# Moving half of the next block's input transposes behind the logits of slot 6 in a two-layer cross-attention kernel

### What does this kernel compute?

```python
x = _L0_xattn_ref(x, ctx, ...)          # a small attention per batch element, its output is the next input
def _cross_attention(q_in, kv_in, wq, bq, wk, bk, wv, bv, wo, bo, bias_k, bias_v):
    qh = (q_in @ wq + bq).reshape(b, q_len, H, K)      # H = 16 heads, K = 128, D = 256
    kh = (kv_in @ wk + bk).reshape(b, t, H, K)
    vh = (kv_in @ wv + bv).reshape(b, t, H, K)
    kh = concatenate([kh, bias_k]); vh = concatenate([vh, bias_v])   # one more key
    weights = softmax(einsum('bqhk,bthk->bhqt', qh, kh) / sqrt(K))
    return einsum('bhqt,bthk->bqhk', weights, vh).reshape(b, q_len, H * K) @ wo + bo
x = x + _cross_attention(_layer_norm(x, ...), ctx, ...)    # layer 1
x = x + _cross_attention(_layer_norm(x, ...), ctx, ...)    # layer 2
x = x + gelu(_layer_norm(x, ...) @ w_fc1 + b_fc1) @ w_fc2 + b_fc2
```

### Which lines change?

The list `projections(U)` gets a fourth part, `early`. The first half X of the next block stays at the end of slot 5. The second half goes into slot 6: on TensorE between its logits and the output projection, on ScalarE ahead of the exponential, and on VectorE behind the subtraction of the maximum and ahead of the sum. The order of use of the two PSUM banks is kept, except where a bias product ("W", in slots 5 and 61) stands behind X at the end of slot 5, which now comes between the halves.

```diff
 def projections(U):
     n, ph = U // 2 + 1, U % 2
-    first, middle, end = [], [], []
+    early, first, middle, end = [], [], [], []
...
     if U % STEPS == 5:
-        at = 2 * (U // STEPS + 1)
-        end = end + [("X", at), ("X", at + 1)]
+        end = end + [("X", 2 * (U // STEPS + 1))]
+    if U % STEPS == 6:
+        early = [("X", 2 * (U // STEPS + 1) + 1)]
...
-    return first, middle, end
+    return early, first, middle, end
...
             def super_slot(U):
...
-                first, middle, end = projections(U)
+                early, first, middle, end = projections(U)
+                for use in early:
+                    evac(use)
                 e.wait_ge(S.sub_done, U + 1)
                 e.activation(s_sb[:], s_sb[:], ACT.Exp, scale=SCALE).then_inc(S.exp_done, 1)
...
                 e.tensor_tensor(s_sb[:].rearrange("p (a h) c -> p a h c", a=2), logits,
                                 four(mx).unsqueeze(3).to_broadcast([P, 2, HG, KEYS]), ALU.subtract).then_inc(S.sub_done, 1)
+                for use in early:
+                    evac(use)
                 e.wait_ge(S.exp_done, U + 1)
...
             for U in range(LAST):
-                first, middle, end = projections(U)
+                early, first, middle, end = projections(U)
                 logits(U)
+                for use in early:
+                    project(use)
                 if U > 0:
                     output(U - 1)
```

### What did one profiled run look like?

One profiled execution on the slowest core, in us unless ns is written; L12 is line 12 of the kernel. 1 busy time (PEld: TensorE's weight loads), 2 busy tenths in 40 slices (PEclk: granted clock), 3 DMA queues, 4 the chain that ended last, 5 costly groups with the idle time before them and its releaser, 6 DMA issues.

```text
span 2359.2 us, 41181 instructions
## 1 busy us (share of the span) xinstructions
PE 2305.7 (98%) x16907; PEld 1967.2 (83%) x16907; DVE 1404.5 (60%) x3019; ACT 1011.4 (43%) x1801; POOL 267.2 (11%) x341
## 2 busy tenths in 40 slices
PE   8998999999999999999999999999999999998999
PEld 6775788888888888888878888888888888887888
DVE  7996456565656565555565555555555555555554
ACT  6775343434333333344444334343434343434564
POOL 4443110000000000000231000000000000011111
PEclk9999999999999999999999999999999999999999
DMA  5321000000000000002210101010101010101221
GB/s 179 103 80 36 1 10 28 10 28 10 28 10 28 10 28 10 28 11 90 81 37 3 35 1 37 1 37 1 37 1 37 1 36 1 37 19 48 72 63 54
DMA packets 62756, 80.68 MB, mean 34 GB/s; under 512 B 4300, under 2 KB 53866, under 8 KB 62570
## 3 DMA queue, kind: packets, MB, share of 16 engines
q1 hardware_dynamic: 62570, 78.04, 10.2%
HBM read 61.25 MB, written 16.78 MB: 33 GB/s over the span
## 4 chain that ended last, share of the span: by engine, by line
PE 91%; issue 4%; DVE 3%; ACT 1%; POOL 1%; SPq 0%; DMA 0%; POOLq 0%; ACTq 0%
PE ps_pr L943 46%; PE ps_o L1047 15%; PE ps_c L1083 9%; PE ps_l L1031 5%; PE ps_o L1127 4%; PE ps_l L915 3%; PE ps_l L1065 2%; PE ps_o L935 1%; PE ps_c L925 1%; PE ps_pr L900 1%; PE ps_pr L904 1%; PE ps_pr L907 1%; PE ps_pr L991 0%; PE ps_pr L981 0%; POOL w_lo_o L447 0%
## 5 line engine op out<-in xcount | busy, mean ns | idle before, releaser
L830 DVE TENSOR_TENSOR cx_lo<-ps_c,cx_hi 128x512 fp32r<-128x512 f32 x256 | 177.1, 692 | 297.8 <-ACT cx_hi L603 297.8
L544 ACT ACTIVATE q_sb<-ps_pr,prm 128x512 f32<-128x512 f32 x256 | 176.3, 689 | 351.5 <-PE ps_pr L943 351.5
L588 ACT ACTIVATE s_sb<-s_sb 128x520 f32<-128x520 f32 x128 | 81.8, 639 | 555.0 <-DVE s_sb L800 555.0
L1047 PE MATMUL ps_o<-w_hi_o,cx_hi 128*128 128x256 f32 x1024 | 299.7, 293 | 5.5 <-POOL w_lo_o L447 5.5
L1047 PE MATMUL ps_o<-w_lo_o,cx_hi 128*128 128x256 f32 x1024 | 286.8, 280 | 0.0
L1047 PE MATMUL ps_o<-w_hi_o,cx_lo 128*128 128x256 f32 x1024 | 286.5, 280 | 0.0
L824 DVE COPY pt_sb<-ps_l 64x512 f32<-64x512 f32 x128 | 88.9, 695 | 331.7 <-PE ps_l L1065 331.7
L1083 PEld LDWEIGHTS ps_c<-pt_sb,v_sb 128*128 128x128 f32 x2048 | 249.6, 192 | 12.4 <-ACT pt_sb L593 1.7
L943 PE MATMUL ps_pr<-h_hi,w_hi_q 128*128 128x512 f32 x640 | 253.9, 397 | 0.0
L943 PE MATMUL ps_pr<-h_hi,w_lo_q 128*128 128x512 f32 x640 | 253.6, 396 | 0.0
L943 PE MATMUL ps_pr<-h_lo,w_hi_q 128*128 128x512 f32 x640 | 253.6, 396 | 0.0
(11 more groups left out here) (144 smaller groups left out, 4232.9 us busy)
## 6 DMA issues: line engine op xcount, KB each, us to landing
x_st<-x_scratch SPq DMA_DIRECT2D x41, 512.0 KB, 3.9
ct_st<-ctx_t SPq DMA_DIRECT2D x16, 512.0 KB, 4.9
x_scratch<-x_st SPq DMA_DIRECT2D x16, 512.0 KB, 2.9
w_raw_q<-weights SPq DMA_DIRECT2D x12, 512.0 KB, 4.3
z_x<-x SPq DMA_DIRECT2D x32, 128.0 KB, 2.2
z_s<-ctx SPq DMA_DIRECT2D x32, 128.0 KB, 2.2
x_scratch<-z_o SPq DMA_DIRECT2D x32, 128.0 KB, 1.8
w_raw_k<-weights SPq DMA_DIRECT2D x8, 512.0 KB, 5.6
```

The costliest lines, as they stand in the source:

```text
L544: e.activation(q_sb[:, place(idx), :], ps_pr[bank][:], ACT.Identity, bias=parameter(0, layer)[:, head:head + 1]).then_inc(S.q_ev, 1)
L588: e.activation(s_sb[:], s_sb[:], ACT.Exp, scale=SCALE).then_inc(S.exp_done, 1)
L830: e.tensor_tensor(cx_lo[:, i, :], ps_c[i][:], cx_hi[:, i, :].bitcast(F32), ALU.subtract).then_inc(S.cxlo_done, 1)
L1047: ins = e.matmul(ps_o[ph][:, D * i:D * i + D], a[:, i, col], b[:, hg, D * hh:D * hh + D], start=(hg == 0 and i == 0 and hh == 0 and n == 0 ...
```

### How long did it take before?

| | |
|---|---|
| time, median of 3 runs | 2360.89 us (2359.97 to 2361.3) |
| profiled execution | 2360.97 us, span 2359.2 us |
| TensorE busy (PE) | 2305.7 us, 98% |
| VectorE busy (DVE) | 1404.5 us, 60% |
| ScalarE busy (ACT) | 1011.4 us, 43% |
| GpSimd busy (POOL) | 267.2 us, 11% |
| chain that ended last | PE 91%, issue 4%, DVE 3%, ACT 1%, POOL 1% |
| mean granted TensorE clock | 0.998 of full speed |

### What happened to the run time?

About level: a run takes 0.25% more time than it did.

The changed kernel takes 2368.33 us (median of 7 runs, 2365.87 to 2369.09) against 2360.61 us for the kernel before beside it: a ratio of 1.0025, 95% interval 1.0016 to 1.0035. By this ratio it is slower by about 0.25%, which is about 6 us; the two medians by themselves are 7.72 us or 0.33% apart, and the interval reaches from 3.8 to 8.3 us. 2356.8 us had been forecast.

The account below looks back on a forecast made before the run. TensorE was taken as the limit in the 128 slots; gains of 0.9 us (13 usual blocks), 1.8 us (two bias-product blocks) and 1.4 us (last block) summed to 4.1 us, giving 2356.8 us, range 2353.5 to 2360.5.

Parts of the forecast that it names:

- The second half of h: In slot 6, behind c_hi on ScalarE: ends near 565.9 us, Q starts near 565.95; 13 usual blocks gain about 0.07 us each.
- the length of h_lo: VectorE's step ending the second half of h: 0.69 us in the old trace, with the half expected near 565.9 us.
- The wait for the PSUM bank: TensorE's wait before transposing the second input half, 11.7 us over 16 blocks: removed, 0.74 us a block, mostly coming back.
- the two blocks with a bias product: They also lose the bias product's 1.1 us wait for the first half: 0.9 us gained each, 1.8 us together.
- the last block: No Q projection or c_hi copy follows; the softmax maximum now follows the first h_lo: about 1.4 us gained.
- if Q did not have to wait: Faster side: Q projection does not wait, 13 x 0.74 = 9.6 us more or less kept, time near 2348 us.
- The slower side: Second-half chain 0.4 us late: 4.3 us lost in 13 blocks against 3.2 gained, 2362 us; slower by over 0.2%: chance 0.04.

### Why was the prediction wrong?

**The main cause.** The second half of h was expected to be ready as late as TensorE had needed it before, so that a block would gain 0.07 us. It came 0.6 us later, since VectorE's subtraction that writes its low part (h_lo) collided with a GpSimd subtraction (c_lo, 2.38 us) and took 1.41 us instead of 0.69 us. Each of 13 blocks (all but those with a bias product and the first) grew by 0.60 us, the ordinary ones from 120.37 to 120.97 us. That is 7.8 us, against a median that rose by 7.7 us; that the two are so near is chance, since the other blocks gave 1.1 us back (6.71 us are left in the profile) and the end of the kernel lost 0.98 us more. With GpSimd held back until VectorE was done, and nothing else changed, the subtraction took 0.69 us, the block 120.23 us and the kernel 2356.07 us, 0.31% less than before by the ratio of runs. That the second half is late by this collision is shown.

**Where the reasoning failed.** The forecast added to the old end of the second half 1.05 us for ScalarE's copy c_hi, which now runs ahead of it, and 0.04 us for ScalarE's own step, and left h_lo at its old 0.69 us. It asked what c_hi delays and not what c_hi releases. GpSimd starts c_lo as soon as c_hi is done, so c_lo moved too: from 0.3 us behind the end of the second h_lo to 1.5 us ahead of its start. The mis-sized term is the length of h_lo, 0.69 us in the forecast and 1.41 us measured; the collision was put at nothing. Counted from the block's first h_lo, the second half was to end at 3.36 us (565.91 - 562.55), and it ended at 3.94 us. The trace before held the warning: one h_lo in the starting stage took 2.49 us beside GpSimd's w_lo_q, and a small cast beside c_lo took 1.95 us where the same cast next to it took 0.28 us:

```profile
321.68 1.95 DVE L744 CAST bw_sb<-bw_f 17x256 fp32r<-17x256 f32 x1
323.66 0.28 DVE L745 CAST bw_sb<-bw_f 17x256 fp32r<-17x256 f32 x1
```

**What was right.** The wait for the PSUM bank did vanish (11.7 us over 16 blocks), and by itself it was worth nearly nothing, since the next block's first Q projection needs both halves of h. With TensorE's order alone put back the kernel took 2364.69 us, and the blocks the same 120.97 us as with the change: the chain on ScalarE and VectorE sets the start of Q. With the collision away, Q waited 0.64 us, against 0.65 us forecast. The kernel then took 2356.07 us, near the 2356.8 us forecast, but that is partly luck: the ordinary block gained 0.14 us and not 0.07 us, the two blocks with a bias product 1.34 and 1.38 us and not 0.9 us each, and from the last block's first h_lo to the end it lost 0.75 us where 1.4 us had been forecast as gained. The forecast had also said that the time would be near 2348 us if Q did not have to wait, 0.74 us a block. With c_hi moved behind the second half on ScalarE, Q waited 0.23 us at its weight load, the ordinary block took 119.66 us (0.71 us less than before) and the kernel 2347.8 us, 0.61% less than before.

**The two blocks with a bias product** were put at 0.9 us gained each. The one in the second layer gained 1.40 us (131.36 to 129.96 us): there the second half comes so late that c_lo has ended, and its h_lo took 0.69 us in the changed kernel too. The one in the first layer gained only 0.03 us (123.66 to 123.63 us). There a cast of the bias product ran into c_lo, 2.15 us after and 1.95 us before; before, both halves of h were done by then, and now the second h_lo stands behind the cast. With GpSimd held back the cast took 0.28 us and this block 122.32 us.

**The last block** was to gain 1.4 us. Its exponential came 2.07 instead of 3.64 us behind the first h_lo, 1.57 us gained. The next exponential followed 11.45 us later, where it had been 10.54 us, which left 0.66 us. Between the 7th and the 10th Gelu of the last stage another 1.50 us went (20.88 us after, 19.38 us before), and by the end of the kernel the gain had turned into 0.98 us lost. Both losses lie where TensorE's clock was low in one kernel and not, or for less long, in the other. In both kernels TensorE waited here for the softmax (2.1 us after, 2.6 us before), and then its clock fell to the lower level, 1.2 GHz. The windows of after, TensorE alone (window, us, busy us, granted clock, DMA share, GB/s):

```profile
2146.94:2148.94 2.00, 0.68 (x4) 0.83 0.79 226
2148.94:2154.94 6.00, 5.68 (x49) 0.50 0.19 64
...
2180.00:2190.00 10.00, 8.36 (x56) 0.83 0.03 9
```

and of before, at the same place:

```profile
2143.12:2147.12 4.00, 0.79 (x5) 1.00 0.59 194
2147.12:2151.12 4.00, 4.00 (x36) 0.57 0.00 0
...
2180.00:2190.00 10.00, 10.00 (x83) 1.00 0.16 52
```

After, the clock stayed at 0.50 for the whole 6.0 us; before, it was 0.57 in 4.0 us and full behind them. After had a second low stretch (0.83 between 2180 and 2190 us), and before none there. The other runs put a price on both. With TensorE's order put back the clock stayed full here, the two exponentials were 8.99 us apart, and up to the first Gelu it took 2.3 us less than after. With c_hi behind the second half the clock was low for 4 us (0.63 and 0.51 in two windows of 2 us), and they were 10.49 us apart. With GpSimd held back it was low for 6 us, as after, and they were 11.43 us apart. The same holds for the second stretch: its three Gelus took 20.89 us with GpSimd held back, where the clock was also 0.83, and 19.38 us in the other two runs, where it was full.

The length of TensorE's wait does not by itself decide how long the clock stays low: the wait was 2.1 us in the changed kernel, with GpSimd held back, and with c_hi behind the second half, and the low stretches were about 6, 6 and 4 us. Ahead of the second stretch TensorE waited 2.3 us for g_lo in the kernel before too, and its clock did not fall. What decides it stays open, so whether the 0.98 us belong to the change is not shown.

**The slower side** had been named, as a second-half chain 0.4 us later than reckoned, without a cause, and twice that was said to be needed for a loss of over 0.2%. The chain came 0.6 us later, and that was enough: the 3.2 us that the blocks with a bias product and the last block were to gain came to 1.4 us and a loss of 0.98 us. With a chance of 0.04 this side was rated too low.

### What carries over to other kernels?

When an instruction moves ahead of another on one engine, follow what its end releases on the engines beside it, and not only what it delays; look for overlaps that the old order happened to avoid. GpSimd work that reads SBUF belongs where VectorE reads PSUM, reduces or idles, and not beside a VectorE subtraction of two SBUF tiles on the critical chain. If a copy that is not urgent starts such work, put the copy behind the urgent instruction: here that alone took the kernel from 2368.33 to 2347.8 us, though about 2 us of this are the clock's at the end of the kernel. Removing a wait from the busiest engine pays only up to the next thing that this engine waits for, here the same block's next input.

### What did the runs show of the hardware?

VectorE and GpSimd blocked each other where they collided, and did not slow each other in proportion. c_lo kept its length (2.37 to 2.42 us) with or without the collision. h_lo ended 0.55 us behind c_lo (564.00 to 564.55 us), so it did most of its 0.69 us of work after c_lo was over. The next small GpSimd copy then took 0.68 instead of 0.21 us and ended 0.07 us behind h_lo. How much an instruction does hardly matters: with GpSimd held back, a product of 64 x 8 elements, 0.16 us by itself, began 0.79 us into c_lo, took 1.63 us and ended 0.02 us behind it.

Not every VectorE instruction was held. Beside c_lo in the kernel before, the reduction of one SBUF tile and the subtraction from PSUM kept their 0.70 us:

```profile
565.46 0.70 DVE L800 TENSOR_TENSOR s_sb<-ps_l,small 128x520 f32<-128x520 f32 x1
566.87 0.70 DVE L803 TENSOR_REDUCE small<-s_sb 128x8 f32<-128x520 f32 x1 [0.71 <-ACT s_sb L588]
```

The Trainium skill, page "SBUF — State Buffer", section "Who interferes with whom", says that VectorE and GpSimd share one pair of SBUF ports under an exclusive lock, and that a VectorE instruction with two SBUF inputs contends with a GpSimd instruction that reads SBUF, while a reduction never does. The traces agree: 1.41 us against 0.69 us for h_lo, and 0.70 us for the reduction. The runs show that it is c_lo beside it that makes h_lo long; that the cause is the ports is what the page says, and no run here tests it.
